# One more matrix product ahead of every chunk of sums in layer 2's attention

**Trace summary.** The page is one execution under the profiler, slowest core; times in us unless marked ns, Lnnn a source line. Parts: engine busy times, 40 slices in busy tenths (PEclk is TensorE's granted clock), DMA queues, the critical chain, the costliest instruction groups (busy, mean ns, idle before and its releaser), DMA issues. The chain is left out here.

```text
span 2977.0 us, 38118 instructions
## 1 busy us (share of the span) xinstructions
PE 2121.1 (71%) x14652; PEld 1426.3 (48%) x14652; DVE 1743.6 (59%) x3530; ACT 761.1 (26%) x1560; POOL 112.6 (4%) x332
## 2 busy tenths in 40 slices
PE   5666671974888888544462996994878888867948
PEld 5665651753454444343342563882333333446636
DVE  2333346636656656454346544555998999967556
ACT  1121112210444545101010332232421413113213
POOL 2000000000010000000000320000000000000000
PEclk9855575885678868555555555995555555558968
DMA  2001001000000000000000000003000000000000
GB/s 79 35 1 36 35 13 45 1 1 1 1 1 1 1 1 1 0 0 0 0 1 0 1 1 1 1 1 75 12 6 0 12 1 1 0 1 1 1 1 9
DMA packets 15476, 28.34 MB, mean 10 GB/s; under 512 B 7755, under 2 KB 13634, under 8 KB 14548
## 3 DMA queue, kind: packets, MB, share of 16 engines
q1 hardware_dynamic: 14787, 25.87, 3.4%
q0 software_dynamic: 512, 0.03, 0.0%
HBM read 22.95 MB, written 2.95 MB: 9 GB/s over the span
## 5 line engine op out<-in xcount | busy, mean ns | idle before, releaser
L1946 DVE TENSOR_REDUCE l2a_score<-ps 128x96 f32<-128x1536 f32 (+2 forms) x252 | 391.8, 1597 | 59.8 <-PE ps L1858 34.7
L1855 PE MATMUL ps<-l2a_moving,l2a_steady 60*128 60x512 bf16 x684 | 243.4, 613 | 57.5 <-ACT l2a_moving L2045 26.9
L631 ACT ACTIVATE l0f_probs_t<-ps 96x384 f32<-96x384 f32 x336 | 159.9, 489 | 168.2 <-PE ps L559 113.0
L716 DVE TENSOR_REDUCE l0f_neg_max<-ps 96x1 f32<-96x288 f32 (+4 forms) x240 | 129.2, 552 | 113.0 <-PE ps L539 105.0
L539 PE MATMUL ps<-l0f_kT,l0f_qT 96*96 96x288 bf16 (+4 forms) x448 | 138.6, 351 | 4.6 <-DVE l0f_neg_half L716 4.6
L559 PE MATMUL ps<-l0f_qT,l0f_kT 99*96 99x384 bf16 x336 | 132.9, 405 | 11.6 <-DVE l0f_qT L623 9.7
L1899 PEld LDWEIGHTS ps<-l2a_v,l2a_weightT 128*128 128x128 f32 (+3 forms) x400 | 93.4, 321 | 39.8 <-issue 32.5
L1899 PE MATMUL ps<-l2a_v,l2a_weightT 128*128 128x64 f32 (+3 forms) x400 | 109.7, 433 | 0.0
L536 PE MATMUL ps<-mask,ident 96*96 96x96 bf16 (+2 forms) x304 | 82.9, 273 | 34.9 <-DVE l0f_neg_max L716 18.3
L1876 PE MATMUL ps<-pack_w,l2a_weight 128*128 128x128 f32 x200 | 62.3, 436 | 55.4 <-DVE l2a_weight L1963 47.6
L2010 ACT ACTIVATE l2a_powers<-l2a_best,l2a_neg_max 128x8 f32<-128x8 f32 x72 | 21.6, 300 | 311.4 <-DVE l2a_neg_max L1968 311.4
(11 more groups left out here) (671 smaller groups left out, 4773.9 us busy)
## 6 DMA issues: line engine op xcount, KB each, us to landing
fno_mixw<-in_fw_mix SPq DMA_DIRECT2D x4, 2304.0 KB, 7.8
txt_weights<-in_pack_up SPq DMA_DIRECT2D x2, 1294.0 KB, 12.1
l_parts<-l2p_split SPq DMA_DIRECT2D x8, 216.0 KB, 5.0
l_loose_q<-l_parts SPq DMA_DIRECT2D x24, 72.0 KB, 2.6
l_loose<-l_parts SPq DMA_DIRECT2D x8, 216.0 KB
l_loose<-in_c_sum_moving SPq DMA_DIRECT2D x1, 936.0 KB
l_loose<-in_c_sum_moving SPq DMA_DIRECT2D x1, 864.0 KB
pack_w<-in_pack_w SPq DMA_DIRECT2D x1, 752.0 KB, 4.8
```

The source lines that it names most:

```text
L631: act.activation(probs_t[:, j % (2 * G), :, :], ps[0:Q, 4 + j % 2, 0:E * Q].rearrange("p (e n) -> p e n", e=E), ACT.Exp).then_inc(probs_re ...
L716: dve.tensor_reduce(out, src, AX.X, ALU.max, negate=True).then_inc(reduced, 1)
L1855: mm = pe.matmul(dst, steady[rows_p, b % 2, 128 * t:128 * t + 128], moving[rows_p, b % 2, 512 * u:512 * u + 512], start=True, stop=(u < t))
L1946: dve.tensor_reduce(score[:, i % 3, R * u0:R * u1], src, AX.X, ALU.max).then_inc(reduced, 1)
```

**Timings so far.**

| What | Value |
|---|---|
| time, median of 3 | 2982.39 us (2978.28 to 2987.96) |
| the profiled execution | 2978.85 us |
| its span in the profile | 2977.0 us |
| TensorE products (PE), busy | 2121.1 us (71%) |
| VectorE (DVE), busy | 1743.6 us (59%) |
| ScalarE (ACT), busy | 761.1 us (26%) |
| mean granted clock of TensorE | 0.652 |

**Reference program.**

```python
scores = jnp.max(Q[:, :, :, None, :] + K[:, :, None, :, :], axis=-1)
if CAUSAL:
    causal_mask = jnp.triu(jnp.ones((T, T), dtype=bool), 1)
    scores = jnp.where(causal_mask[None, None], -jnp.inf, scores)
topk_vals, topk_idx = jax.lax.top_k(scores, k)
attn = jax.nn.softmax(topk_vals, axis=-1)
Vg = jnp.take_along_axis(V[:, :, None, :, :], topk_idx[..., None], axis=3)
ctx = jnp.einsum('bhtk,bhtkd->bhtd', attn, Vg)
ctx = ctx.transpose(0, 2, 1, 3).reshape(B, T, d)
return ctx @ Wo.T
```

**Modification.** Ahead of the sums of every chunk, after the wait for VectorE's reading, TensorE multiplies the two constant mask tiles (32 rows, 128 x 512) into the first bank of the chunk. The first sum of the chunk starts that bank anew (`start=True`), so nothing of the product is read.

```diff
                         n = first_chunk[i] + c
                         if n >= 2:
                             pe.wait_ge(reduced, n - 1)
+
+                        pe.matmul(ps[:, WIDE * (n % 2), :], mask_s[:, :], mask_m[:, :], start=True, stop=True)
                         for u in range(u0, u1):
                             start = TILE * ((u1 - 1 - u) % 2)
                             rows_p = slice(start, start + SUM_ROWS)
```

**Effect.** The kernel now needs 2.6% more time.

The kernel became slower: 3065.95 us (median of 4 runs, 3054.80 to 3070.64) against 2985.18 us before (4 runs, one more than in the table above), a ratio of 1.0263 with a 95% interval of 1.0221 to 1.0304. The profiled execution took 3067.57 us, its span is 3065.8 us.

A forecast was written before the change was run, and what follows sets the result against it. It took layer 2's attention as bound by a TensorE-VectorE loop with TensorE at 1.2 GHz. Of 106 us of added products 76 us stay in the loop; a quarter hidden leaves 55 us, 3037 us; predicted 3035 us, range 2938 to 3065.

The forecast's parts named there:

- That it would be slower, and through this loop: Layer 2's attention: VectorE waits for TensorE, which has little room at 1.2 GHz; 55 us on the end; chance of slower 0.49.
- The price of one product: TensorE's queue in layer 2's attention: each added product costs 0.42 us, 252 of them 106 us.
- the cheaper step: Layer 2's attention: two sums end after 0.61 us, three after 1.03 us, so one more product costs 0.42 us.
- How much would be hidden: Layer 2's attention: 76 us stays in the loop; VectorE's queue of finished chunks hides perhaps a quarter, leaving 55 us.
- the first chunks: Each of 72 steps: first chunk made while VectorE closes the step before, leaving 180 x 0.42 = 76 us in the loop.
- The rival, the clock: Layer 2's attention: denser TensorE granted 2.4 GHz, VectorE's 59.8 us waits shrink some 40, time 2942 us; chance of faster 0.39.

**Why the prediction was right, and where its sum was short.**

**The main cause.** In this stage TensorE and VectorE work in a loop, and the added product makes TensorE later for each chunk, the up to three sums that VectorE reduces at once. It holds TensorE for about 0.53 us at the 1.2 GHz level: no sum of the chunk, in either half of the array's rows, starts beside it. The stage became 85.8 us longer; VectorE's waits ahead of its reductions grew by 75.1 us, from 59.8 to 134.9 us, and the busy time of its reductions by 10.9 us, mostly overlap between them that was lost. With 252 products in the 60-row shape of the sums instead, each in the half of the rows that the first sum does not use, the kernel took 2984.80 us against 2975.93 us before on the same chip: 1.0031 times, in place of 1.0263.

**That it would be slower, and through this loop.** Right. The prediction took TensorE as too busy in the stage to hide the products, and said that VectorE would wait for it; the waits more than doubled. It read this from a stretch in which TensorE was busy 88.78 of 100 us, which is more than the stage has as a whole: there it was busy 461.48 of 548.40 us before, idle for 87 us, and is idle for 45 us now. The sign was also in part luck: a slower kernel had a chance of 0.49, a faster one 0.39, and no row that the prediction used settled which clock would be granted.

**The price of one product: too small.** This is the term that was mis-sized. The prediction took 0.42 us, the step from the second to the third sum of a chunk, which share their shape; 252 of them came to 106 us. The trace of the changed kernel has 0.53 to 0.54 us from the added product to the first sum, and the load of the sums' weights starts no sooner: 252 x 0.53 = 134 us. With as many products in the 60-row shape of the sums, in the rows of the first sum, a chunk took 0.43 us more than without one; the stage became 62.9 us longer, not 85.8 us, and the kernel took 3045.18 us against 2975.93 us before on the same chip. The kernel before shows the dearer step as well, from its own mask product to the sums of the next chunk, 0.54 us (start, and length from first start to last end, in us):

```profile
2418.79 0.60 PE L1858 MATMUL ps<-l_mask_m,l_mask_s 32*128 32x512 bf16 x1
2419.33 1.03 PE L1855 MATMUL ps<-l2a_moving,l2a_steady 60*128 60x512 bf16 x3
```

The prediction took the cheaper step. The Trainium skill has a rule that bears on this: by "TensorEngine Tiling (Array Packing)", section "Key Properties", a change of the tiling mode, and not merely of the tile, drains TensorE. The trace fits it: the changed kernel's sums and their loads, in both halves, wait behind the 32-row product and 0.1 us more goes by per product, while the loads start beside a 60-row product. No run here changes the mode and keeps the operands, but products of one shape in layer 0 that change both operands follow each other without such a loss, 0.32 us apart for 384 columns.

**How much would be hidden: about right for the loop, wrong for the first chunks.** The prediction took the first chunk of each step as free, since VectorE is then still closing the step before, and hid a quarter of the other 180. With the product ahead of those 180 alone the stage was 73.4 us longer, of 95 us: 23% hidden. With the product ahead of the 72 first chunks alone it was still 11.1 us longer, where the prediction had nothing. Put together: 180 x 0.42 less a quarter gave 55 us; 180 x 0.53 less 23%, and 11 us for the first chunks, give 84 us, close to the 85.8 us of the stage. The measured difference of the whole kernel is 80.8 us. The forecast of 3035 us lies 31 us short of the 3065.95 us, which is 0.95 us above the upper end of the stated range, 3065 us; 3 of these us are the time before, 2985.18 us where the forecast started from 2982.39 us.

**The rival, the clock.** The prediction gave a faster kernel a chance of 0.39, with 2942 us if the fast clock were granted for most of the stage. That clock was not granted: over the 635.4 us of the stage TensorE was busy for 590.74 us at a granted clock of 0.50 throughout, as before. In the kernel before, too, products were under way in all of the 20 us from 2600 to 2620 us, at 0.50. The Trainium skill says of the clock ("TensorE: Matmul & The Clock Gate", section "What's actually happening") that the default state is throttled and that activity releases it. Here the activity that 252 more products brought did not release it. Whether a denser product would have, and whether that would pay, was not tried.

**What to carry to other kernels.**

Work that only keeps an engine busy is hidden only when the engine would wait at that place, and it does not stand ahead of a result that another engine waits for; 180 of the 252 products here stood on that path, and even the other 72 cost 11.1 us. Price an added product by the step from it to the instruction that follows, in its own shape: here a 32-row product ahead of 60-row sums took 0.53 us, and one of 60 rows 0.43 us. A second row half that stands idle took such work for nearly nothing when the product had the shape of the sums; look for it before adding to the half in use.

**What the runs showed of the hardware that was not expected.**

The 60-row sums run side by side in two halves of the rows, and a fourth product fits in the gap that a chunk of three leaves: with it the chunk held the queue for 0.96 us, the same as without. A product of 32 rows, which uses fewer of the array's rows, costs more than one of 60 rows ahead of the same sums: 1.49 against 1.39 us for the chunk. It also holds back sums in the half that it does not use: in a chunk with one sum in each half, both start 0.53 us behind it.
